# New fractions for the order of the steps, and NB from 6 to 5: three experts reach SBUF in float32 by parts

## The diff under test

NB goes from 6 to 5. Experts 0 to 4 are cast in DRAM (40 pieces, before 48), and experts 5 to 7 come in float32 by parts (24 parts of 1 MB, before 16). PART_AT puts the casts of the parts at new places: 5 in expert 3, 7 each in experts 4 and 5, and 5 in expert 6. All fractions of AT change; those of the shared expert (b) and of the routing (r) get larger for the most part, those of the DRAM casts (c) begin half a group earlier and end earlier.

```diff
@@ -17,7 +17,7 @@
 NH = 16
 NE = 8
 
-NB = 6
+NB = 5
 NT = 16
 NG = 8
 GT = 256
@@ -52,12 +52,14 @@
 
 
 AT = {
-    "t0": (-0.04, 0.04, 0.25, 0.0, 0.08, 0.6),
-    "t1": [(i + 0.5) / 24 for i in range(24)],
-    "t2": (0.1, 0.3, 0.37, 0.44, 0.51, 0.58, 0.63, 0.69, 0.68, 0.76, 0.74, 0.79, 0.84, 0.87, 0.93, 0.97, 1.05),
-    "b": (0.12, 0.27, 0.42, 0.57, 0.7, 0.8, 0.9, 1.0),
-    "r": (0.08, 0.14, 0.2, 0.36, 0.45, 0.3, 0.55, 0.65, 0.8, 1.1, 1.15, 1.2, 1.25),
-    "c": [(i + 0.5) / 8 for i in range(8)],
+    "t0": (-0.047, 0.155, 0.31, 0.032, 0.168, 0.794),
+    "t1": (0.019, 0.04, 0.041, 0.129, 0.173, 0.177, 0.28, 0.297, 0.372, 0.378, 0.414, 0.432, 0.471, 0.505, 0.597,
+           0.612, 0.622, 0.659, 0.72, 0.721, 0.828, 0.872, 0.966, 0.991),
+    "t2": (0.261, 0.332, 0.339, 0.363, 0.502, 0.625, 0.653, 0.667, 0.662, 0.804, 0.669, 0.863, 0.939, 0.952, 0.989,
+           1.02, 1.051),
+    "b": (0.243, 0.32, 0.341, 0.503, 0.68, 0.832, 0.888, 0.973),
+    "r": (0.053, 0.201, 0.264, 0.432, 0.603, 0.336, 0.656, 0.797, 0.831, 0.839, 1.246, 1.395, 1.618),
+    "c": (-0.544, -0.154, -0.114, -0.062, 0.361, 0.466, 0.494, 0.807),
 }
 
 CHAIN = {"first": 2, "choose": 5, "choose2": 5, "weights": 5, "weights2": 4, "ranks": 5, "places": 6, "rows": 4}
@@ -137,8 +139,8 @@
 
 
 PART_AT = {at: q for q, at in enumerate(
-    [(NB - 2, m) for m in (4, 10, 16, 18)] + [(NB - 1, m) for m in (2, 6, 10, 14, 17, 19)]
-    + [(NB, m) for m in (2, 5, 8, 11, 14, 17)])}
+    [(NB - 2, m) for m in (4, 8, 12, 16, 18)] + [(e_, m) for e_ in (NB - 1, NB) for m in (2, 5, 8, 11, 14, 17, 19)]
+    + [(NB + 1, m) for m in (2, 5, 8, 11, 14)])}
 
 
 def cast_part(q):
```

## The computation

```python
y = _layernorm(x)
q, k, v = y @ wq, y @ wk, y @ wv            # per head, 16 heads of 64
ret = ((q @ k.T) * D) @ v                   # D: causal decay gamma**(s-t)
norm = groupnorm(ret) * gn_scale + gn_bias
x = x + (silu(y @ w1) + norm) @ w2          # silu: gate * sigmoid(gate)

xf = _layernorm(x)
topw, topi = top_k(softmax(xf @ router_w), 2)            # 8 experts
routed = sum_e combine[e] * (silu(xf @ w1[e]) @ w2[e])   # 1024 x 1024 each
gate, up = split(xf @ shared_gate_up)
shared = sigmoid(xf @ shared_gate_w) * ((silu(gate) * up) @ shared_down)
x = x + routed + shared
```

## Where the time went without the edit

| | before |
|---|---|
| median of 3 runs | 767.65 us |
| profiled execution, its own time | 763.49 us |
| span of the profile (slowest core, core 7) | 761.9 us |
| spans of the 8 cores | 749.4 to 761.9 us |
| TensorE (PE) busy | 672.0 us, 88% |
| VectorE (DVE) busy | 345.4 us, 45% |
| mean granted TensorE clock, by core | 0.968 to 0.977 |
| DMA, mean over the span | 172 GB/s, 131.35 MB |

### One profiled run, no edit

The page is one execution under the profiler, slowest core; times in us unless marked ns, Lnnn a source line. Parts: engine busy times, 40 slices in busy tenths (PEclk is TensorE's granted clock), DMA queues, the critical chain, the costliest instruction groups (busy, mean ns, idle before and its releaser), DMA issues.

```text
span 761.9 us, 15999 instructions; the slowest of 8 cores (749.4 to 761.9 us)
## 1 busy us (share of the span) xinstructions
PE 672.0 (88%) x5736; PEld 450.5 (59%) x5736; DVE 345.4 (45%) x904; ACT 279.8 (37%) x482; POOL 238.4 (31%) x225
## 2 busy tenths in 40 slices
PE   2378889899899798999997896999999999995995
PEld 2255566575675565756655473757666575754472
DVE  3446657678587577683876753201001022313200
ACT  3354442641634335515331210333433333431342
POOL 1233132422603523324013133342524334340304
PEclk9997899999999999999999997999999999999998
DMA  8999999999999999999817297979999999999528
GB/s 193 222 214 160 172 157 112 134 157 128 125 142 118 137 151 125 148 104 153 102 57 192 111 198 221 292 110 290 173 285 223 280 235 262 251 234 265 83 52 129
DMA packets 48677, 131.35 MB, mean 172 GB/s; under 512 B 6976, under 2 KB 7360, under 8 KB 48592
## 3 DMA queue, kind: packets, MB, share of 16 engines
q0 software_dynamic: 27984, 64.02, 60.5%
q1 hardware_dynamic: 20176, 65.14, 29.9%
q10 hardware_dynamic: 432, 1.08, 0.5%
HBM read 132.96 MB, written 58.11 MB: 251 GB/s over the span
## 4 chain that ended last, share of the span: by engine, by line
PE 44%; DMA 22%; DVE 13%; issue 11%; ACT 3%; POOL 2%; SPq 2%; DVEq 1%; another core or an unknown queue 1%; POOLq 0%; ACTq 0%
DMA stage<-wl 14%; PE P L711 9%; PE P L727 9%; PE P L675 8%; DMA xr<-x 5%; PE P L631 4%; PE P L516 3%; DMA out<-xr 3%; PE P L687 2%; POOL rstd L1216 2%; DVE u L857 2%; DVE pb L827 2%; DVE stt L777 2%; DVE gate L860 2%; ACT x L1111 1%
## 5 line engine op out<-in xcount | busy, mean ns | idle before, releaser
L711 PE MATMUL P<-xst,ew 128*128 128x288 bf16 x1024 | 136.5, 290 | 9.4 <-DVE xst L1014 9.1
L675 PE MATMUL P<-x2T,wgu_sb 128*128 128x256 bf16 x1024 | 121.4, 277 | 4.0 <-issue 3.5
L711 PEld LDWEIGHTS P<-xst,ew 128*128 128x128 bf16 x1024 | 98.9, 99 | 38.1 <-issue 13.3
L675 PEld LDWEIGHTS P<-x2T,wgu_sb 128*128 128x128 bf16 x1024 | 100.2, 99 | 20.4 <-issue 6.5
L727 PE MATMUL P<-ew,hT 128*128 128x512 bf16 x512 | 111.8, 379 | 0.0
L1014 DVE COPY xst<-P 128x1024 bf16<-128x1024 bf16 (+1 forms) x40 | 25.5, 637 | 154.4 <-PE P L698 150.2
L1216 POOL TENSOR_TENSOR rstd<-gtmp,mhalf 128x16 bf16<-128x16 f32 x16 | 46.7, 2918 | 155.3 <-DVE gtmp L838 155.3
L1147 ACT ACTIVATE hT<-P 128x288 bf16<-128x288 f32 x128 | 51.2, 412 | 106.1 <-PE P L711 99.3
L1261 POOL DMA_INDIRECT out<-yb,meta x32 | 51.1, 1596 | 113.1 <-ACT yb L1158 113.1
L727 PEld LDWEIGHTS P<-ew,hT 128*128 128x128 bf16 x512 | 49.9, 98 | 59.0
L1158 ACT ACTIVATE yb<-P,meta 128x512 f32<-128x512 f32 x64 | 44.0, 687 | 69.2 <-PE P L727 67.4
(11 more groups left out here) (136 smaller groups left out, 849.7 us busy)
## 6 DMA issues: line engine op xcount, KB each, us to landing
wbd<-we POOLq DMA_DIRECT2D x48, 512.0 KB, 51.6
ew<-wbd SPq DMA_DIRECT2D x12, 2048.0 KB, 20.5
stage<-wl SPq DMA_DIRECT2D x16, 1024.0 KB
xr<-x SPq DMA_DIRECT2D x16, 512.0 KB, 17.4
out<-xr SPq DMA_DIRECT2D x16, 512.0 KB, 16.2
wgu_sb<-wgu POOLq DMA_DIRECT2D x1, 4096.0 KB, 59.7
x2rd<-x SPq DMA_DIRECT2D x16, 256.0 KB
w1a_sb<-w1a POOLq DMA_DIRECT2D x1, 2048.0 KB, 29.1
```

The lines of the kernel that those rows point to most:

```text
L675: mm = e.matmul(bank[:, GT * j:GT * j + GT], wgu[:, 2048 * k + col:2048 * k + col + 128], x2T[g % 2][:, GT * k:GT * k + GT], start=(k == 0 ...
L711: mm = e.matmul(bank[:, 0:HC], ew[e_ % 3][:, 1024 * k + 128 * f_:1024 * k + 128 * f_ + 128], xst[e_ % 2][:, CAP * k + HC * c:CAP * k + HC ...
```

## On the chip

New time over old: 0.9896, so faster.

| | before | after |
|---|---|---|
| median time | 770.11 us (14 runs) | 762.11 us (14 runs) |
| ratio, 95% interval | | 0.9896 (0.9862 to 0.9930) |
| profiled execution, its own time | 763.49 us | 762.05 us |
| span of the profile (slowest core) | 761.9 us (core 7) | 760.5 us (core 3) |
| first `l1` matmul of the experts, median of the cores | 467.5 us | 452.2 us |

The change makes the kernel 8 us faster. The last two lines, from the first start of L711 (after: L713, two lines further down) on each core, say that attention with the turn gains 15.3 us and the experts lose 13.7 us.

A forecast was written before the change was run, and what follows sets the result against it. The prediction took weight transfer by DMA, about 250 GB/s, to bound the experts from about 580 to 700 us, and TensorE to bound attention. It summed 767.65 + 14 - 8 to about 774 us, 8 times in 10 between 758 and 787 us.

The forecast's parts named there:

- The extra transfer costs about 14 us at the end: Experts: 4.2 MB more weights cost 17 us at 250 GB/s, an earlier start returns about 3 us, leaving about 14 us.
- Eight casts fewer leave DMA freer, but TensorE is the bound there: Attention: dropping eight DRAM casts frees DMA, but TensorE sets the pace; no gain in time was counted for it.
- The turn to the experts keeps its order: Passage from attention to the experts: its order was claimed unchanged, with no term in the sum.
- I take 8 us from the waits for rstd and the smaller ones together: Attention: new fractions win 8 us from TensorE's waits, among them 8.1 us for rstd and 3.5 us at the shared expert.
- Strongest way to the other side: Attention and experts: about 15 us of waits vanish, all but 5 us of transfer hidden, 758 us; faster by over 0.5%: 0.22.
- +14 - 8 = +6: Whole kernel: about 14 us added by the experts' parts, 8 us won in attention, from 767.65 to about 774 us.

## Review

### Why the prediction was wrong

The main cause of the gain is the new order of steps in attention, which is worth more than the 8 us that the forecast gave it. Alone it made the kernel 13 us faster (0.9833, 0.9781 to 0.9885), and 17.1 us by the mean over all cores. NB = 5 with its parts alone made it 14.7 us slower (1.0190, 1.0101 to 1.0278), 13.0 us by the mean over all cores. So the order makes the gain and the parts take from it. In the traces before and after, attention is 15.3 us shorter and the experts are 13.7 us longer on the median core.

- "The extra transfer costs about 14 us at the end": right in mechanism, and in size as far as the parts alone and the two traces show (14.7 and 13.7 us). The experts took 301.1 us instead of 287.4. In the last of the stretches where TensorE waits, DMA moves 263 GB/s on the slowest core (247 before), and 4.2 MB more go through it. With half the bytes in every part (one execution) the waits for transposed rows fell from 17.9 to 1.2 us and the experts to 278.9 us. VectorE waits 86 us for parts (46 before), and the copies of transposed rows are held behind the casts, as forecast.
- "Eight casts fewer leave DMA freer, but TensorE is the bound there": supported. On one chip and with the new order, the experts started at 455.1 us with 48 casts and at 456.8 us with 40; with 40 casts and the old order they started at 473.4 us.
- "The turn to the experts keeps its order": right; it took 36.7 us before and 36.5 us after on the median core.
- "I take 8 us from the waits for rstd and the smaller ones together": this is the step that failed, by its size. The order alone gains 13 us by time, 15.3 us by the traces of before and after, and 16.6 us of attention between two kernels with 40 casts on one chip. The forecast read the waits between 100 and 400 us on one core, 8.1 us for rstd; from the start of the program they are 13.0 to 13.4 us on every core, and beside them stands a single wait of 10.4 us for the copy of q, at 33 us, which those rows do not reach. Both nearly vanish. Not all of it comes back as time: waits for the normalized tiles grew by 9 us in the first groups.
- What the forecast took as removable waits depends on what else stands in the program of the engine that makes the value. Moving only the step that reads rstd took its 13 us away and gave 4 us of time, because TensorE then waited 25 us (core 4; 10 before) for the copies of q; in the order of the steps ScalarE's scaling of the next tiles stands among these copies. With that scaling also moved behind the copies the kernel gained 8 us, and putting both back into the kernel after the change gave 783.84 us, 1.0101 of before. So the gain needs these two. That they are its larger part is not shown, since 8 us and 13 us have intervals that overlap.
- "Strongest way to the other side: the order removes about 15 us, and all but 5 us of the transfer is hidden": the first half happened. By the traces the second did not, as the experts are 13.7 us longer; by time it stays open, because the change and the order alone, on two chips, are only 0.6% apart (0.9896 and 0.9833).
- The sum was therefore +14 - 8 = +6 where the parts cost about 14 and the order won 13 to 17 us, and its sign came out wrong.

What stays open. The two parts of the change measured singly nearly cancel: they multiply to 1.002, and the change gives 0.9896. By the mean over all cores they make -4 us (-17.1 and +13.0). The remaining 4 to 10 us are not accounted for: the runs are few, the chips differ, and an effect of the two on each other isn't ruled out. With the parts already in, the order is worth about 22 us across chips (0.9896 over 1.0190).

Of the order's gain some 5 to 9 us lie in the other fractions or in their joining with these two, and none of them was tried singly. (Of the eight fractions of the shared expert five get smaller and three larger; those of the routing get larger for the most part.) ScalarE's wait of 65 us at the second layernorm, which the new order takes away, isn't a gain by itself: with only the two parts above it was 84 us and the kernel 8 us faster, and with all but these two it was gone and the ratio was 1.0101, against 1.0190 with no new fractions, with intervals that overlap.

### What to carry to other kernels

Before pricing a new order, add up the waits of the engine that sets the pace over the whole stage and on more than one core, the first groups too. A wait that is taken away by moving its reader is worth only what the next operation in line can use; look at what the producing engine has ahead of it in its own program. Where DMA is busy all the time, price added bytes by the rate in that stretch (4.2 MB at 250 GB/s is 17 us; 13.7 us was paid by the traces). Where two changes go in together, time each alone and both on one chip, or their sum cannot be checked.

### What the runs showed of the hardware

Halving the parts' bytes lowered the landing time of a part by far more than half, from a median of 25.6 us after the change to 6.2 us with half parts, both on core 3. So most of the 25.6 us was not the time of the part's own bytes. The gathers of rows, which go out on GpSimd's queue and were not changed, landed faster too: a median of 6.8 us instead of 13.3 us on the same core. The parts are issued on SyncE's queue, and in the kernel after both together move 243 to 263 GB/s from 600 to 700 us on cores 3 and 4. The Trainium skill says in "DMA: Bandwidth & Descriptors", section "Issuing engines are not separate DMA queues", that transfers from any engine run on the same 16 DMA engines and interleave; the trace agrees, with the gathers at half their landing time once the other queue's parts are halved.

The Trainium skill's page "DMA: Bandwidth & Descriptors" gives, in "Specifications", about 358 GB/s as the limit of HBM for one core. No run here shows whether the experts reach it. In the experts no stretch of 50 us of either kernel moved more than 269 GB/s by the DMA count, on any core; but this count isn't the traffic of HBM: over the whole span of before it is 172 GB/s where the profile has 251 GB/s read and written in HBM. Added bytes were therefore priced by the measured DMA rate.
